# A graph attention network on one core: another order of the first three iterations, and one more wait on GpSimd

**Profile.** One profiled execution on the slowest core, in us unless ns is written; L12 is line 12 of the kernel. 1 busy time (PEld: TensorE's weight loads), 2 busy tenths in 40 slices (PEclk: granted clock), 3 DMA queues, 4 the chain that ended last, 5 costly groups with the idle time before them and its releaser, 6 DMA issues. The chain is left out here.

```text
span 1279.3 us, 24844 instructions
## 1 busy us (share of the span) xinstructions
PE 1186.1 (93%) x8353; PEld 831.4 (65%) x8353; DVE 1135.4 (89%) x3326; ACT 1022.6 (80%) x1846; POOL 843.1 (66%) x628
## 2 busy tenths in 40 slices
PE   3798899999999999999999999999999999999995
PEld 3665566666666666666666666666677777766763
DVE  6799999999999999989998999899988888887755
ACT  3587688878887887888788878887899999999763
POOL 1455577756765665566556656665688888888875
PEclk9799899999999999999999999999999999999998
DMA  8764335334422222332222222422334444534422
GB/s 260 180 178 103 92 91 124 79 80 97 85 43 58 59 51 49 51 59 50 50 50 59 50 50 58 60 42 58 75 67 107 109 83 110 106 84 108 99 67 66
DMA packets 248747, 107.15 MB, mean 84 GB/s; under 512 B 204936, under 2 KB 240812, under 8 KB 248620
## 3 DMA queue, kind: packets, MB, share of 16 engines
q1 hardware_dynamic: 248620, 105.57, 37.1%
HBM read 42.62 MB, written 12.58 MB: 43 GB/s over the span
## 5 line engine op out<-in xcount | busy, mean ns | idle before, releaser
L467 PE MATMUL f_bank<-w_hi,g_hi 128*128 128x256 bf16 x1532 | 419.0, 273 | 2.6 <-DVE g_lo L936 2.1
L467 PE MATMUL f_bank<-w_lo,g_hi 128*128 128x256 bf16 x1532 | 418.9, 273 | 0.0
L467 PE MATMUL f_bank<-w_hi,g_lo 128*128 128x256 bf16 x1532 | 418.8, 273 | 0.0
L651 ACT ACTIVATE f_bank<-f_bank,cols 128x512 f32<-128x512 f32 x384 | 252.6, 658 | 151.7 <-PE f_bank L455 151.1
L455 PE MATMUL f_bank<-nt_hi,w_hi 128*128 128x512 f16 x768 | 292.5, 381 | 48.2 <-DVE g_lo L936 47.7
L936 DVE TENSOR_TENSOR g_lo<-f_bank,g_hi 128x512 bf16<-128x512 f32 x384 | 260.4, 679 | 74.3 <-ACT g_hi L659 74.0
L455 PE MATMUL f_bank<-nt_lo,w_hi 128*128 128x512 f16 x768 | 292.2, 381 | 0.0
L455 PE MATMUL f_bank<-nt_hi,w_lo 128*128 128x512 f16 x768 | 292.2, 381 | 0.0
L659 ACT ACTIVATE g_hi<-f_bank 128x512 bf16<-128x512 f32 x384 | 227.1, 592 | 54.9 <-PE f_bank L467 52.1
L834 DVE SCALAR_TENSOR_TENSOR junk<-x_store,attn_row 128x256 f32<-128x256 f32 x384 | 239.2, 678 | 0.0
L1222 POOL TENSOR_TENSOR x_store<-x_store,g_row 128x1024 f32<-128x1024 f32 x47 | 151.9, 3233 | 131.0 <-DVE x_store L947 131.0
(11 more groups left out here) (85 smaller groups left out, 2093.2 us busy)
## 6 DMA issues: line engine op xcount, KB each, us to landing
stage<-in_adj SPq DMA_DIRECT2D x16, 512.0 KB, 5.0
x_store<-in_x SPq DMA_DIRECT2D x16, 512.0 KB, 4.4
mask<-mask_store SPq DMA_DIRECT2D x32, 256.0 KB, 2.9
stage<-in_x SPq DMA_DIRECT2D x16, 512.0 KB, 4.1
out<-stage SPq DMA_DIRECT2D x15, 512.0 KB, 3.2
x_store<-in_L_gnn_W SPq DMA_DIRECT2D x6, 1024.0 KB, 6.9
mask_store<-mask SPq DMA_DIRECT2D x16, 256.0 KB, 3.0
pt_hi<-p_hi SPq DMA_TRANSPOSE x48, 3.1
```

What stands on the lines that cost most here:

```text
L467: mm = pe.matmul(f2_bank[:, t, :], a[q % 3][:, t * P:(t + 1) * P], b[:, l, c, :], start=(c == 0 and i == 0 and t % 2 == 0), stop=(c == FC ...
L651: act.activation(f1_bank[q % NB1][:], f1_bank[q % NB1][:], ACT.Gelu, bias=b1_col[:, l, c:c + 1])\
```

**Starting point.**

- median of 3 runs: 1277.55 us (1276.8 to 1280.62)
- profiled execution: 1281.0 us, span 1279.3 us
- PE (TensorE) busy: 1186.1 us, 93%
- DVE (VectorE) busy: 1135.4 us, 89%
- ACT (ScalarE) busy: 1022.6 us, 80%
- POOL (GpSimd) busy: 843.1 us, 66%
- DMA, mean over the span: 84 GB/s

**Computes.**

```python
mask = adjacency_matrix.astype(jnp.float32) + jnp.eye(n, dtype=jnp.float32) > 0
x = node_features
for l in range(3):
    si = x @ attn_w[l, :d]
    sj = x @ attn_w[l, d:]
    scores = si[:, :, None] + sj[:, None, :] + attn_b[l]
    scores = jnp.where(scores >= 0, scores, 0.2 * scores)
    attn = jax.nn.softmax(jnp.where(mask, scores, -jnp.inf), axis=-1)
    h = layernorm(x + jnp.einsum('bij,bjd->bid', attn, x), g1[l], beta1[l])
    ff = gelu(h @ W1[l] + b1[l]) @ W2[l] + b2[l]        # 256 -> 1024 -> 256
    x = layernorm(h + ff, g2[l], beta2[l])
return _layernorm(input_x + x)
```

**Change tried.** On all engines and in the queue of the DMAs, the operations of the first three iterations stand in another order; none is added or left out. The inputs are loaded ahead of the adjacency, the first node dots go ahead of the first mask, and the three shifts through W1 stand together behind the first aggregation. In GpSimd's `iteration` a wait is added, in the 40 iterations that have node dots (u from 3 to 42): `x_low(u + 3)` waits until VectorE has written the row bias of iteration u + 5, which VectorE's `iteration` has as its last operation, behind `node_dots(u + 5, 0)` and `p_low(u + 3)`.

```diff
--- before.py
+++ after.py
@@ -331,62 +331,62 @@
                 row(g2_row[:], g2.partition_broadcast(P), s_row2)
                 row(beta2_row[:], beta2.partition_broadcast(P), s_row2)
 
-            load_adj(0)
             load_x(0)
             load_attn()
+            load_columns()
+            load_adj(0)
             load_x(1)
-            load_columns()
             load_adj(1)
+            load_x(2)
+            load_w1(0)
+            load_x(3)
+            transpose_p_high(0)
             load_adj(2)
-            load_w1(0)
-            load_x(2)
-            transpose_p_high(0)
-            load_x(3)
             store_mask(0)
             transpose_p_low(0)
-            load_adj(3)
-            load_w2(0)
             store_mask(1)
             load_w1(1)
...
@@ -484,72 +484,72 @@
                 mm.then_inc(s_b1ps, FC)
 
             pe.wait_ge(s_ident, 1)
+            columns()
             scores(0)
             scores(1)
-            columns()
-            shift_through_w1(0)
             scores(2)
             aggregate(0, 0)
             aggregate(0, 1)
+            shift_through_w1(0)
             shift_through_w1(1)
             shift_through_w1(2)
-            scores(3)
             aggregate(1, 0)
             aggregate(1, 1)
+            scores(3)
             pe.wait_ge(s_whi, 1)
             pe.wait_ge(s_w1lo, KD)
             hidden(0, 0)
             hidden(0, 1)
-            scores(4)
             pe.wait_ge(s_b1, L)
             hidden(0, 2)
             pe.wait_ge(s_whi, 2)
             pe.wait_ge(s_w2lo, 1)
             project(0, 0)
             hidden(0, 3)
+            scores(4)
+            hidden(0, 4)
             project(0, 1)
-            hidden(0, 4)
+            hidden(0, 5)
             project(0, 2)
...
@@ -691,79 +691,79 @@
             leaky(2)
             normalise1(0)
             n_high(0)
+            split_w2_high(0)
             exps(2)
-            split_w2_high(0)
             split_w1_high(1)
+            x_high(2)
             p_high(2)
-            x_high(2)
             act.wait_ge(s_b1, 1)
             gelu(0, 0)
             g_high(0, 0)
             gelu(0, 1)
+            g_high(0, 1)
             gelu(0, 2)
-            g_high(0, 1)
+            normalise1(1)
             g_high(0, 2)
+            n_high(1)
+            gelu(0, 3)
...
@@ -977,122 +977,122 @@
 
             dve.memset(warm[:], 0.0).then_inc(s_warm, 1)
             dve.wait_ge(s_attn_p, 16)
+            node_dots(0, 1)
+            node_dots(0, 0)
             dve.wait_ge(s_const, 4)
             make_mask(0)
-            node_dots(0, 1)
-            node_dots(0, 0)
+            row_bias(0)
             row_max(0)
-            row_bias(0)
             negative_max(0)
             node_dots(1, 1)
+            node_dots(1, 0)
+            node_dots(2, 1)
+            columns()
             make_mask(1)
-            node_dots(1, 0)
             denominator(0)
             row_bias(1)
             p_low(0)
-            node_dots(2, 1)
-            columns()
+            node_dots(2, 0)
             row_max(1)
             negative_max(1)
-            node_dots(2, 0)
             make_mask(2)
-            row_bias(2)
+            node_dots(3, 1)
             row_max(2)
             residual(0, 0)
+            denominator(1)
+            row_bias(2)
             residual(0, 1)
             layer_norm1_stats(0)
-            denominator(1)
+            node_dots(3, 0)
             p_low(1)
+            split_w1_low(0, 0)
+            row_bias(3)
+            split_w1_low(0, 1)
+            n_low(0)
             negative_max(2)
-            node_dots(3, 1)
-            split_w1_low(0, 0)
-            split_w1_low(0, 1)
-            node_dots(3, 0)
...
@@ -1276,32 +1276,32 @@
             rstd(0, 0)
             split_w2_low(0)
             x_low(2)
+            rstd(0, 1)
             shift_rows()
-            rstd(0, 1)
             pool.wait_ge(s_row, 48)
             skip_scale(0)
             pool.wait_ge(s_shift, 1)
             skip_shift(0)
             skip_scale(1)
+            x_low(3)
             rstd(0, 2)
-            x_low(3)
             skip_shift(1)
             skip_scale(2)
             rstd(1, 0)
+            skip_shift(2)
+            rstd(0, 3)
+            x_low(4)
             pool.wait_ge(s_row2, 48)
             new_x_scale(0)
-            skip_shift(2)
-            x_low(4)
-            rstd(0, 3)
-            split_w2_low(1)
+            new_x_shift(0)
             rstd(1, 1)
             new_x_scale(1)
-            new_x_shift(0)
             new_x_shift(1)
+            split_w2_low(1)
             rstd(0, 4)
             x_low(5)
 
-            def iteration(u, agg_, exp_, fin_, split):
+            def iteration(u, agg_, exp_, dots_, fin_, split):
                 skip_scale(u)
                 rstd(1, u - 1)
                 new_x_scale(u - 1)
@@ -1315,11 +1315,13 @@
                     split_w2_low(split)
                 if agg_:
                     rstd(0, u + 2)
+                if dots_:
+                    pool.wait_ge(s_cb, u + 6)
                 if exp_:
                     x_low(u + 3)
 
             for u in range(3, U):
-                iteration(u, u + 2 < U, u + 3 < U, layer(u - 1) == L - 1, w2_beside(u))
+                iteration(u, u + 2 < U, u + 3 < U, u + 5 < U, layer(u - 1) == L - 1, w2_beside(u))
             o = stage[(U - 1) % 2]
             pool.wait_ge(s_x0[(U - 1) % 2], 16 * (PL // 2))
             pool.tensor_tensor(o[:], o[:], across(beta2_row, L - 1), ALU.add).then_inc(s_xt, 1)
```

More of the change, by code:

```diff
@@ L332, in load_late_rows @@
                 row(beta2_row[:], beta2.partition_broadcast(P), s_row2)
-            load_adj(0)
             load_x(0)
             load_attn()
+            load_columns()
+            load_adj(0)
             load_x(1)
-            load_columns()
             load_adj(1)
+            load_x(2)
+            load_w1(0)
+            load_x(3)
+            transpose_p_high(0)
             load_adj(2)
-            load_w1(0)
-            load_x(2)
-            transpose_p_high(0)
-            load_x(3)
             store_mask(0)
             transpose_p_low(0)
-            load_adj(3)
-            load_w2(0)
             store_mask(1)
             load_w1(1)
+            load_w1(2)
             transpose_p_high(1)
-            load_w1(2)
+            load_w2(0)
+            load_adj(3)
+            transpose_p_low(1)
             transpose_n_high(0)
-            transpose_p_low(1)
+            store_mask(2)
+            transpose_n_low(0)
             load_x(4)
-            transpose_n_low(0)
+            load_rows()
             load_x(5)
-            load_rows()
             transpose_p_high(2)
-            store_mask(2)
+            store_mask(3)
+            transpose_p_low(2)
+            transpose_n_high(1)
             load_adj(4)
-            transpose_p_low(2)
-            load_late_rows()
[L364 to L370, removed]
+            load_adj(5)
+            transpose_n_low(1)
+            transpose_p_high(3)
+            store_mask(4)
+            load_adj(6)
+            transpose_p_low(3)
+            load_late_rows()
             load_x(6)
-            load_adj(6)
-            store_mask(4)
             transpose_n_high(2)
@@ L376, in _ @@
             transpose_n_low(2)
+            load_w2(1)
+            load_x(7)
             transpose_p_high(4)
+            store_mask(5)
+            transpose_n_high(3)
             transpose_p_low(4)
-            load_x(7)
-            transpose_n_high(3)
-            store_mask(5)
-            load_adj(8)
[L383 to L389, removed]
+            load_x(8)
+            store_mask(6)
+            transpose_n_low(3)
+            transpose_p_high(5)
+            transpose_p_low(5)
+            store_mask(7)
+            load_w2(2)
+            load_adj(8)
             def step(u):
@@ L509, in _ @@
             hidden(0, 3)
+            scores(4)
+            hidden(0, 4)
             project(0, 1)
-            hidden(0, 4)
+            hidden(0, 5)
             project(0, 2)
-            hidden(0, 5)
+            hidden(0, 6)
+            aggregate(2, 0)
+            hidden(0, 7)
             project(0, 3)
-            aggregate(2, 0)
-            hidden(0, 6)
             aggregate(2, 1)
             project(0, 4)
-            hidden(0, 7)
+            hidden(1, 0)
             project(0, 5)
-            hidden(1, 0)
+            hidden(1, 1)
             project(0, 6)
-            hidden(1, 1)
+            hidden(1, 2)
             project(0, 7)
-            hidden(1, 2)
+            aggregate(3, 0)
+            hidden(1, 3)
+            aggregate(3, 1)
+            hidden(1, 4)
+            project(1, 0)
             scores(5)
-            hidden(1, 3)
-            project(1, 0)
-            hidden(1, 4)
             project(1, 1)
-            aggregate(3, 0)
             hidden(1, 5)
@@ L535, in _ @@
             project(1, 3)
-            aggregate(3, 1)
```

(156 more changed lines are left out.)

**Outcome.** Change in run time: -3.6%.

The change takes the median from 1278.13 to 1231.76 us, a ratio of 0.9644 with a 95% interval of 0.9617 to 0.967. The profiled execution took 1231.8 us, with a span of 1230.1 us.

The account below looks back on a forecast made before the run. VectorE sets when accumulators come free in a steady iteration, and TensorE waits for it. From 1277.55 us the prediction took 31 for the wait and 6 for the new order, giving about 1240 us, range 1222 to 1260.

Parts of the forecast that it names:

- The halt: Steady iteration: two of VectorE's node dots take 2.34 and 2.56 us beside GpSimd's operations, against 0.42; 4.06 us standing still.
- TensorE can only win its idle time: Steady part: VectorE wins up to 4 us an iteration, TensorE only its waits for accumulators, about 36 us in all.
- The term for the wait, 31 us: GpSimd's new wait in 40 iterations removes 85% of TensorE's 36 us of steady waits for accumulators: 31 us.
- The term for the new order, 6 us: Reordered first iterations: half of TensorE's 11.8 us of waits for the subtractions in the first 200 us goes, 6 us.
- The way to the other side: GpSimd's pair, 4.84 us, collides with the next iteration's other four dots, reciprocal root 0.5 us later; about 1292 us; slower 0.05.

**Why the prediction was right, and where its terms were off.**

**The main cause** of the gain of 46 us is the one line on GpSimd: it holds back GpSimd's low half of the inputs until VectorE's dots, low half of the weights and row bias are through, and these no longer stand still, about 4 us an iteration. An iteration went from 25.31 to 23.89 us on average over the 29 iterations between 3 and 32, which is 41 us. With the wait alone, the kernel took 1233.53 us against 1280.39 (ratio 0.9642); with the new order of the first iterations alone 1280.2 us (ratio 1.0001, interval 0.9983 to 1.0018); with both 1231.76 against 1278.13 (0.9644).

**The halt** was read rightly in its size: a dot with both operands in SBUF took 2.34 or 2.56 us beside a GpSimd operation, and 0.42 us otherwise. The prediction saw it on the dots; it was on them in 22 of the 29 iterations, and in the other 7 on the low half of the weights (3.14 instead of 1.21 us) and the row bias (2.31 instead of 0.22). GpSimd need not start later for the dots to be free: with reductions of one tensor in their place at the old time, four took 1.40 us beside GpSimd's low half. That the place of the operands decides is borne out by one kind of operation, a tensor_tensor: with both operands in SBUF it was halted (the low half of the weights), with one of them in PSUM it was not (the subtraction took 0.69 us beside GpSimd's low half and 0.68 otherwise, the sum `add_ff` 1.22 us beside the skip scale and 1.21 otherwise). The number of operands is not the whole rule, for the row bias reads one tensor and was halted. The Trainium skill, "SBUF — State Buffer", section "Who interferes with whom", says that a VectorE instruction with two SBUF inputs contends with a GpSimd instruction that reads SBUF, and one with at most one SBUF input outside certain fast modes does not; the traces agree with both (2.34 against 0.42 us; the reductions).

**"TensorE can only win its idle time"**, and not the 4 us that VectorE wins in an iteration, was right in kind, though the gain came out a little above that idle time (below). How far it goes can be read from four kernels, by the stretch from the start of the first dot to the start of the subtraction that frees the accumulator:

| kernel, in iterations 11 to 32 | stretch of VectorE, us | length of most iterations, us |
|---|---|---|
| before | 661.44 - 654.71 = 6.73 | 25.30 |
| dots with one operand, no wait | 638.22 - 632.45 = 5.77 | 24.33 |
| only the skip scale held back | 656.59 - 652.00 = 4.59 | 23.90 |
| after the change (less 0.39 us idle) | 647.82 - 645.07 = 2.75 | 23.90 |

From 6.73 to 5.77 each microsecond is paid in full (0.96 against 0.97); both rows put the knee at about 5.33 us, and below it nothing is paid. Iterations 4 to 10 fit: 6.68 us with 25.25 before, 6.29 us with 24.86 for the dots with one operand. Of the 3.98 us that VectorE won in an iteration, 1.40 counted and 2.58 were slack. Holding back one of the two GpSimd operations would have been enough in the steady part, as the third row shows.

**The term for the wait, 31 us, was mis-sized**; with the wait alone the kernel measured 47 us less, of which 43 can be traced to the wait. Three things were missing. First, it took 85% of the waits in the steady part, and all 35.9 us went. Second, a wait costs more than its idle time: without it the next matmul starts 0.16 us before the transposes ahead of it end (0.44 us behind their start, for 0.60 us). So 1.23 us of idle time cost 1.40 us, over 29 iterations 41 us. Third, the wait already acts in iteration 3, where the row bias took 0.22 instead of 2.09 us, another 1.9 us. The remaining 4 us or so lie ahead of the first time that GpSimd waits, where the two kernels list the same operations; they are no effect of the wait that the runs show, and executions of one kernel differ by as much.

**The term for the new order, 6 us, failed**: the order alone measured 0, with an interval of about 2 us to either side. Taking half of the early waits for subtractions, 11.8 us, for it had no row behind it, and they did not shrink: in the profiled executions they were 16.7 us with the order alone, 14.8 with the whole change and 7.5 with the wait alone. The first feed-forward matmul does start earlier (50.0 instead of 55.9 us). That the sum came as near as it did is partly luck, for the two errors went against each other: it took 37 us off, and 46 were measured.

**The way to the other side**, in which GpSimd's pair of operations collides with the next iteration's other four dots and delays the reciprocal root, did not come: these still take 0.42 us each, and GpSimd is done with the skip scale at 652.35 us, ahead of the norm's statistics that it needs next. VectorE now waits itself 2.02 us for TensorE ahead of `add_ff`, which makes that room.

What stays open is what the new order is worth. The scatter of a few us goes with TensorE's granted clock, averaged over an execution: the kernel before took 1274.1 and 1274.42 us at 0.988 and 1278.76 to 1282.15 at 0.984 to 0.987. From 192 to 1200 us that clock is 1.00 (2.4 GHz) in all six profiles; ahead of that they differ, as from 128 to 160 us with 0.89 in the kernel before and 1.00 with the wait alone. So the difference most likely lies early, where the new order acts. The order alone took 1276.54 to 1276.69 us at 0.984 and 1279.49 to 1281.9 at 0.980 to 0.983; at 0.984 the kernel before took 1279.57 to 1280.57. So at an equal clock the order looks 3 to 4 us faster, and its executions at a lower clock use that up. Whether the order causes the lower clock, and whether it is worth 2 us beside the wait, the runs do not tell.

**What to carry to other kernels.**

A long "busy" time can be a halt: compare the longest and the shortest duration of the same shape, in every layer, and look at what GpSimd does in the long ones. Where GpSimd has slack, one wait that moves its reads of SBUF beside VectorE's work on PSUM can be worth more than a new order; here, one line gave the whole gain. Price such a gain by what the bottleneck engine waits for it, not by the halts removed: of 4 us an iteration only 1.4 counted.

**What the runs showed of the hardware.**

- An operation with one small operand can be halted too: the row bias, a tensor_scalar on 128x4 elements, took 2.32 us instead of 0.22 beside GpSimd's skip scale. The Trainium skill, "VectorE: DVE Perf Modes", section "Mode 2×_2P — use both read ports for one tensor", says that a tensor_scalar from SBUF can read its one tensor through both read ports, which the halt agrees with; no run tried the row bias in another form. A reduction of 128x256 elements was not halted in the same iteration.
- The two engines take turns: with GpSimd's low half and skip scale back to back, one dot got in between them (the first halted dot ended at 657.74 us, 0.28 us after the low half), and the skip scale took 2.53 instead of 2.37 us.
